# The third layer's expert slots: fetching rows through an inverse table instead of scattering rows to slots

## The edit

`route_slots` now inverts the mapping. For each of the 32 tiles of choices, VectorE makes a one-hot of the slot's place in its tile (128 wide) and a one-hot of its tile (20 wide), the latter multiplied once by the choice's tile number and once by the token's place plus one. 32 accumulated products on TensorE leave, for each slot, the number of the row that belongs in it, or zero. The rows themselves are stored to DRAM in token order during routing, twice, once with each choice's weight. `expert_slots` fetches 20 tiles of 128 rows with indirect DMAs; the transposes of each group of 4 tiles are now placed between the experts, with one PSUM buffer of their own, and the output tiles have 3 buffers in place of 4.

```diff
+            sp.wait_ge(row_ready, 2)
+            for k in range(2):
+                if k:
+                    sp.wait_ge(copied, 1)
+                sp.dma_start(rows[k * TOK:(k + 1) * TOK, :].rearrange("(t p) w -> p t w", p=P), XR[k][:, :, :]).then_inc(rows_set, 16)
...
+            pe.wait_ge(named_set, 2)
+            for n in range(NA):
+                pe.wait_ge(lanes_set, n // 8 + 1)
+                mm = pe.matmul(found[:, :, :].rearrange("p a j -> p (a j)"), atlane[:, n, :],
+                               named[:, n, :, :].rearrange("p a j -> p (a j)"), start=(n == 0), stop=(n == NA - 1))
...
-            step.then_wait(dve, dve.tensor_tensor(slotf[:, :, :], slotf[:, :, :], dump[:, :, :], ALU.subtract))
             step.then_wait(dve, dve.tensor_tensor(slotf[:, :, :], slotf[:, :, :], live[:, :, :], ALU.mult))
-            step.then_wait(dve, dve.scalar_tensor_tensor(idx[:, :, :], slotf[:, :, :], -1.0, dump[:, :, :], ALU.add, ALU.add))
+            step.then_wait(dve, dve.tensor_scalar(spot[:, :], slotf[:, :, :].rearrange("p k t -> p (k t)"), -1.0, None, ALU.add))
+            step.mark(dve.tensor_scalar(lane[:, :], spot[:, :], P - 1, None, ALU.bitwise_and))
+            step.then_wait(dve, dve.tensor_scalar(tile[:, :], spot[:, :], 7, None, ALU.arith_shift_right))
+            step.mark(dve.tensor_copy(lanef[:, :], lane[:, :]))
+            step.then_wait(dve, dve.tensor_copy(tilef[:, :], tile[:, :]))
+            grid = [P, NA, SJ]
+            step.then_wait(dve, dve.tensor_tensor(attile[:, :, :], spread(tilef[:, :], grid),
+                                                  countj[:, :].unsqueeze(1).broadcast_to(grid), ALU.is_equal))
+            dve.tensor_tensor(named[:, :, 0, :], attile[:, :, :], spread(choice[:, :], grid), ALU.mult).then_inc(named_set, 1)
+            dve.tensor_scalar(named[:, :, 1, :], attile[:, :, :], token[:, :], None, ALU.mult).then_inc(named_set, 1)
+            part = [P, 8, P]
+            for q in range(NA // 8):
+                n = slice(8 * q, 8 * q + 8)
+                dve.tensor_tensor(atlane[:, n, :], spread(lanef[:, n], part), lane128[:, :].unsqueeze(1).broadcast_to(part),
+                                  ALU.is_equal).then_inc(lanes_set, 1)
+            dve.wait_ge(found_ready, 1)
+            step.mark(dve.tensor_scalar(blank[:, :], found[:, 1, :], 0.5, None, ALU.is_lt))
+            step.then_wait(dve, dve.tensor_scalar(number[:, :], found[:, 0, :], float(P), None, ALU.mult))
+            step.mark(dve.tensor_tensor(blank[:, :], blank[:, :], spare[:, :], ALU.mult))
+            step.then_wait(dve, dve.tensor_tensor(number[:, :], found[:, 1, :], number[:, :], ALU.add))
+            step.mark(dve.tensor_scalar(source[:, :], number[:, :], -1.0, 0.0, ALU.add, ALU.max))
+            step.then_wait(dve, dve.scalar_tensor_tensor(home[:, :], number[:, :], -1.0, blank[:, :], ALU.add, ALU.add))
...
         @block.gpsimd
         def _(pool):
-            for t in range(TT):
-                for k in range(2):
-                    pool.indirect_dma_start(slots, bass.IndirectOffsetOnAxis(ap=idx[:, k, t:t + 1], axis=0),
-                                            XR[k][:, t, :], None).then_inc(put, 16)
             for j in range(SJ):
-                if j == 0:
-                    pool.wait_ge(home_set, 1)
+                pool.indirect_dma_start(XS[:, j, :], None, rows,
+                                        bass.IndirectOffsetOnAxis(ap=source[:, j:j + 1], axis=0)).then_inc(rows_in[j // 4], 16)
+            for j in range(SJ):
                 pool.wait_ge(out_kept, j + 1)
...
         @block.sync
         def _(sp):
-            sp.wait_ge(put, 16 * 2 * TT)
-            for g in range(SJ // 4):
-                rows = slots[g * 512:(g + 1) * 512, :].rearrange("(j p) w -> p j w", p=P)
-                sp.dma_start(XS[:, 4 * g:4 * g + 4, :], rows).then_inc(rows_in[g], 16)
             sp.wait_ge(sent, 16 * SJ)
...
         @block.tensor
         def _(pe):
-            for g in range(SJ // 4):
-                pe.wait_ge(rows_in[g], 16)
-                if g >= 4:
-                    pe.wait_ge(turn_kept, g - 3)
+            pe.wait_ge(w_in, 16 * 3 * NE)
+
+            def turn_rows(g):
+                pe.wait_ge(rows_in[g], 64)
+                if g:
+                    pe.wait_ge(turn_kept, g)
                 for t in range(4):
-                    mm = pe.transpose(outp[g % 4][:, t, :], XS[:, 4 * g + t, 0:P], ident[:, :])
+                    mm = pe.transpose(turn[:, t, :], XS[:, 4 * g + t, 0:P], ident[:, :])
                 mm.then_inc(turned, 1)
-            pe.wait_ge(w_in, 16 * 3 * NE)
-            pe.wait_ge(turn_kept, SJ // 4)
 
             def up(e):
+                pe.wait_ge(turn_kept, group_of(e) + 1)
...
+            turn_rows(0)
             for e in range(NE):
                 up(e)
+                if e + 1 < NE and group_of(e + 1) > group_of(e):
+                    turn_rows(group_of(e + 1))
                 if e:
                     down(e - 1)
             down(NE - 1)
```

More of the change, by code:

```diff
@@ L1816 @@
 ROW = P + 2
+WROW = P + 1
+NA = 2 * TT
 YROWS = 2 * TOK + SLOTS
@@ L1825, in l2_moe @@
         sb, pb, sem = scope(nc, ctx, "moe")
-        XR = [sb(f"XR{k}", [P, TT, ROW]) for k in range(2)]
-        XS = sb("XS", [P, SJ, ROW])
-        idx = sb("idx", [P, 2, TT], I32)
+        XR = [sb(f"XR{k}", [P, TT, WROW]) for k in range(2)]
+        XS = sb("XS", [P, SJ, WROW])
+        source, home = sb("source", [P, SJ], I32), sb("home", [P, SJ], I32)
         W = {n: sb("W" + n, [P, NE, 512]) for n in ("g", "u", "d")}
-        slots = nc.dram_tensor("moe_slots", (SLOTS + 2 * TOK, ROW), F32, kind="Internal").ap()
+        rows = nc.dram_tensor("moe_rows", (2 * TOK, WROW), F32, kind="Internal").ap()
         Y = nc.dram_tensor("moe_Y", (YROWS, P), F32, kind="Internal").ap()
-        w_in, slots_set, y_set = sem("w_in"), sem("slots_set"), sem("y_set")
+        w_in, rows_set, y_set = sem("w_in"), sem("rows_set"), sem("y_set")
         with ExitStack() as early:
@@ L1839, in l2_moe, with route_slots @@
                                     (same, d["same16"]), (pickrow, d["pickrow"])], (wr, lg))
-            route_slots(nc, d, ident, lg, prio, digits, same, pickrow, XR, XS, idx, W, slots, Y, w_in, slots_set, y_set)
-        expert_slots(nc, x, ident, XR, XS, idx, W, slots, Y, w_in, slots_set, y_set)
-def route_slots(nc, d, ident, lg, prio, digits, same, pickrow, XR, XS, idx, W, slots, Y, w_in, slots_set, y_set):
+            route_slots(nc, d, ident, lg, prio, digits, same, pickrow, XR, XS, source, home, W, rows, Y, w_in, rows_set, y_set)
+        expert_slots(nc, x, ident, XR, XS, source, home, W, rows, Y, w_in, rows_set, y_set)
+def route_slots(nc, d, ident, lg, prio, digits, same, pickrow, XR, XS, source, home, W, rows, Y, w_in, rows_set, y_set):
     R = P // NE
@@ L1858, in route_slots @@
         cnt, flag = sb("cnt", [P, 1]), sb("flag", [P, 1])
-        tokid, dump, base = sb("tokid", [P, TT]), sb("dump", [P, 2, TT]), sb("base", [P, NE])
+        token, choice, base = sb("token", [P, 1]), sb("choice", [P, NA]), sb("base", [P, NE])
+        count128, countj = sb("count128", [P, P]), sb("countj", [P, SJ])
+        lane128 = sb("lane128", [P, P], BF16)
+        spot, lane, tile = (sb(n, [P, NA], I32) for n in ("spot", "lane", "tile"))
+        lanef, tilef = sb("lanef", [P, NA], BF16), sb("tilef", [P, NA])
+        atlane, attile = sb("atlane", [P, NA, P], BF16), sb("attile", [P, NA, SJ])
+        named = sb("named", [P, NA, 2, SJ], BF16)
+        spare, blank, number = sb("spare", [P, SJ]), sb("blank", [P, SJ]), sb("number", [P, SJ])
         kept2, prod2 = sb("kept2", [P, 2, TT, NE]), sb("prod2", [P, 2, TT, NE])
@@ L1868, in route_slots @@
         places = pb("places", [P, 2, TT * NE])
+        found = pb("found", [P, 2, SJ])
         pp, lastp, cutp = places[:, 0, :].rearrange("p (t e) -> p t e", e=NE), places[:, 1, :], votes[:, P:2 * P]
@@ L1873, in route_slots @@
         dve_step, pool_step = sem("dve_step"), sem("pool_step")
-        blank_ready, ids_made = sem("blank_ready"), sem("ids_made")
+        copied, row_ready = sem("copied"), sem("row_ready")
+        lanes_set, named_set, found_ready = sem("lanes_set"), sem("named_set"), sem("found_ready")
         block = ctx.enter_context(nc.Block(no_gpsimd_drain=True))
@@ L1885, in _ @@
                 sp.dma_start(y, zeros[:, :]).then_inc(y_set, 16)
[L1886 to L1889, removed]
+            sp.wait_ge(row_ready, 2)
[3 more added lines that the diff above has]
+                sp.dma_start(rows[k * TOK:(k + 1) * TOK, :].rearrange("(t p) w -> p t w", p=P), XR[k][:, :, :]).then_inc(rows_set, 16)
+            sp.wait_ge(rows_set, 32)
             sp.wait_ge(y_set, 32)
@@ L1896, in _ @@
             step.mark(pool.memset(T[:, :], 0))
[L1897 to L1901, removed]
             step.mark(pool.iota(base[:, :], pattern=[[CAP, NE]], base=0, channel_multiplier=0,
```

(62 more changed lines are left out.)

## The computation

```python
capacity = max(1, int(CF * N / E))
probs = jax.nn.softmax(xf @ router_w.T, axis=-1)
topw, topi = jax.lax.top_k(probs, K)
topw = topw / (topw.sum(-1, keepdims=True) + 1e-06)
...
keep = rank < capacity
pos = jnp.where(keep, rank, capacity)
disp = jnp.zeros((E, capacity + 1, D), x.dtype).at[se, pos].set(xf[st])
disp = disp[:, :capacity]
g = jnp.einsum('ecd,edf->ecf', disp, wg)
u = jnp.einsum('ecd,edf->ecf', disp, wu)
eo = jnp.einsum('ecf,efd->ecd', jax.nn.silu(g) * u, wd)
...
out = jnp.zeros_like(xf).at[st].add(contrib)
```

## Baseline

| what | value |
| --- | --- |
| time, median of 3 | 2020.6 us (2019.37 to 2026.57) |
| time of the profiled execution | 2026.7 us |
| its span in the trace | 2025.0 us |
| busy share of the span: TensorE, VectorE, ScalarE, GpSimd | 76%, 64%, 37%, 43% |
| TensorE busy from 1429 to 1480 us | 4.87 us |
| GpSimd busy from 1429 to 1480 us | 30.89 us |

### Profiler output for the unedited kernel

The page is one execution under the profiler, slowest core; times in us unless marked ns, Lnnn a source line. Parts: engine busy times, 40 slices in busy tenths (PEclk is TensorE's granted clock), DMA queues, the critical chain, the costliest instruction groups (busy, mean ns, idle before and its releaser), DMA issues. The chain is left out here.

```text
span 2025.0 us, 25396 instructions
## 1 busy us (share of the span) xinstructions
PE 1533.3 (76%) x8233; PEld 898.2 (44%) x8233; DVE 1292.2 (64%) x2908; ACT 757.3 (37%) x1151; POOL 878.7 (43%) x574
## 2 busy tenths in 40 slices
PE   3999999999899999998666869552185736767547
PEld 2555455555555555555424546341164212222436
DVE  5567777777577777676675245677124669989514
ACT  1444444444344444544253213210021455445012
POOL 0455665566455566656200400000512028898133
PEclk9899999999999999998878759765587859888658
DMA  1000000000000000000000000005112012211232
GB/s 52 6 6 0 5 5 5 5 5 6 1 6 6 5 5 5 5 0 1 13 0 7 1 6 16 14 7 187 39 40 67 19 36 83 82 64 52 49 120 71
DMA packets 47259, 55.96 MB, mean 28 GB/s; under 512 B 8816, under 2 KB 34696, under 8 KB 46912
## 3 DMA queue, kind: packets, MB, share of 16 engines
q1 hardware_dynamic: 44272, 49.00, 8.0%
q0 software_dynamic: 2912, 6.02, 0.9%
HBM read 42.85 MB, written 12.15 MB: 27 GB/s over the span
## 5 line engine op out<-in xcount | busy, mean ns | idle before, releaser
L486 ACT ACTIVATE l0a_E<-l0a_ring 128x1024 f32<-128x1024 f32 x192 | 150.4, 810 | 185.9 <-DVE l0a_scrap L892 178.8
L384 POOL TENSOR_TENSOR l0a_acc<-l0a_acc,l0a_E 128x1536 f32<-128x1536 f32 (+2 forms) x96 | 201.0, 2093 | 9.1
L2602 PE MATMUL mx_ysum<-mx_hst,main_ident 128*128 128x512 f32 x256 | 143.9, 698 | 50.0 <-POOL mx_hst L2690 43.2
L2703 POOL TENSOR_TENSOR mx_dBu<-mx_XI,mx_BB 128x1024 f32<-128x1024 f32 x64 | 137.6, 2177 | 83.7 <-DVE mx_XI L2766 83.7
L643 PE MATMUL l0a_agg<-l0a_E,l0a_VH 128*64 128x512 f32 (+3 forms) x768 | 150.5, 498 | 0.1
L643 PE MATMUL l0a_agg<-l0a_E,l0a_F 128*64 128x512 f32 (+3 forms) x768 | 148.9, 505 | 0.8 <-ACT l0a_F L447 0.8
L2675 ACT ACTIVATE mx_dA<-mx_DT,mx_A 128x512 f32<-128x512 f32 x128 | 88.2, 690 | 98.8 <-DVE mx_hst L2783 98.8
L887 DVE TENSOR_TENSOR l0a_ring<-l0a_ring,l0a_cap 128x256 f32<-128x256 f32 x128 | 55.0, 430 | 108.6 <-PE l0a_ring L633 108.6
L925 DVE RECIPROCAL l0a_AT<-l0a_RB 128x128 f32<-128x128 f32 x128 | 111.9, 920 | 1.5
L2602 PEld LDWEIGHTS mx_ysum<-mx_hst,main_ident 128*128 128x128 f32 x256 | 53.9, 219 | 120.9 <-POOL mx_hst L2690 61.9
L384 POOL TENSOR_TENSOR l0a_acc<-l0a_E 128x1792 f32<-128x1792 f32 x16 | 64.4, 4024 | 81.0 <-ACT l0a_E L486 81.0
(11 more groups left out here) (493 smaller groups left out, 3764.4 us busy)
## 6 DMA issues: line engine op xcount, KB each, us to landing
mx_BB<-mx_brows SPq DMA_DIRECT2D x32, 512.0 KB, 3.6
me_W<-in_f_w SPq DMA_DIRECT2D x16, 256.0 KB
l0a_wp<-in_wqkv SPq DMA_DIRECT2D x16, 192.0 KB
moe_Wg<-in_f_wg SPq DMA_DIRECT2D x8, 256.0 KB
moe_Wu<-in_f_wu SPq DMA_DIRECT2D x8, 256.0 KB
moe_Wd<-in_f_wd SPq DMA_DIRECT2D x8, 256.0 KB
moe_Y<-rt_zeros SPq DMA_DIRECT2D x2, 1024.0 KB, 11.0
e_back<-moe_Y SPq DMA_DIRECT2D x8, 256.0 KB, 4.7
```

The costliest lines, as they stand in the source:

```text
L384: pool.tensor_tensor(dst, src, E[:, :, ecol[jt]:ecol[jt] + w], ALU.add).then_inc(acc_done, 1)
L486: act.activation(E[:, :, at:at + n], pair(k % 2)[:, :, 0:n], ACT.Exp).then_inc(exp_done, 1)
L2602: mm = pe.matmul(ysum[h][:, c * 512:(c + 1) * 512], ident[:, :], hst[:, k % DEEP, c * 512:(c + 1) * 512], start=(n == 0), stop=(n == NS - ...
L2703: pool.tensor_tensor(dBu[:, k % DEEP, :], du_of(h, b), BB[:, q % 3, :], ALU.mult).then_inc(dBu_ready, 1)
```

## Expected

GpSimd's indirect DMAs were taken to bound the stretch before the first expert, TensorE the experts. First product 32 us earlier, less 4 and about 2 us given back, nets 26 us: 1995 us, 8 times in 10 between 1987 and 2003.

## Measured

The edit saved 1.7% of the run time.

| | before | changed |
| --- | --- | --- |
| median | 2021.13 us (2019.37 to 2026.57, 4 runs) | 1987.04 us (1985.67 to 1994.22, 4 runs) |
| profiled execution, its span | 2026.7 us, 2025.0 us | 1988.37 us, 1986.7 us |
| ratio to before, 95% interval | | 0.9834 [0.9803, 0.9865] |

The kernel is 34 us faster; by the interval, 27 to 40 us. A second set of 5 runs of the changed kernel, beside 9 of the kernel before, gave 1989.49 against 2023.84 us, a ratio of 0.9832 [0.9819, 0.9846].

The account below looks back on a forecast made before the run.

Parts of the forecast that it names:

- the kernel waits for the issue of these DMAs, one every 1.27 us: Between routing and first expert: only GpSimd's 32 scatters move the kernel, 1.27 us each; TensorE waits 50.8 us for rows.
- the first product would come 32 us earlier: First expert's product: 21 us after the slot numbers instead of 53, from 10.5 + 1.8 + 3.8 + 3 + 2.
- The added work to invert the mapping: After the slot numbers, ahead of the scatter's place: VectorE operations with the last TensorE products behind them, estimated at 10.5 us.
- The pause between the two blocks: At the block's end, before the fetches: costs 1.8 us, as before.
- The three issue steps to the fourth fetch: Before the first transposes: only 4 fetches stand ahead, three steps of 1.27 us, 3.8 us.
- its landing: Fetched rows, before the first transposes: about 3 us to land.
- the first group of transposes and its copy: Ahead of the first product: one group takes about 2 us in place of 6.5 for five.
- 6 us would be given back in the experts: Experts: four transpose groups between them, nearly 1 us each, 4 us; first expert meets more low clock, about 2 us.
- the sum is 26 us: Whole kernel: net gain of 26 us, from a first product 32 us earlier less the time given back.
- The way to a slower kernel: Fetches at 5 us each starve TensorE, clock stays low, end near 2050 us; slower by over 0.5%: chance 0.02.

## Review

### Why the prediction was right on the cause and short on the size

**The main cause.** The kernel is 34 us faster (2021.1 to 1987.0 us) because TensorE no longer waits for 32 indirect DMAs issued one after the other before the first expert, but for 4. A scatter of rows to slots can't be overlapped with the experts, as any tile of tokens may hold a row for the first slot; a fetch by slot can, as a group of four tiles is complete by itself. Two parts were measured alone. With TensorE made to wait for all 20 fetches, its wait for rows rose from 10.5 to 29.6 us: 19.1 us of the gain are the overlap of 16 fetches. With 12 idle fetches put ahead of the first group and the overlap kept, it rose to 25.5 us: 15.0 us are the 12 fewer DMAs. With both, it was 44.7 us, and the kernel took 2026.7 us, 4 us more than the kernel before in the same runs.

**That the kernel waits for the issue of these DMAs, one every 1.27 us.** Right. Scatters took 0.96 us each and 0.30 us between them, fetches 0.95 and 0.30. The Trainium skill (DMA: Bandwidth & Descriptors, section "SWDGE vs HWDGE vs iDMA") says that for DMAs issued from GpSimd, direct and indirect, software on that engine computes the descriptors. The traces agree so far as they can: GpSimd is busy 0.95 us for each DMA in either direction. The pace is that of the issue and not of the landing, as a fetched tile landed 2.6 us (median) after its issue while the next ones were already being issued. No run varied the bytes of a row.

**That the first product would come 32 us earlier.** It came 33.0 us earlier. The terms were these. The added work to invert the mapping was put at 10.5 us; it takes 9.3 us, and only 8.5 us of that are added, as 0.9 us of the old work fell away, which the forecast didn't subtract. The pause between the two blocks, from the finished tables to GpSimd's first DMA, took 1.8 us, as forecast (1439.14 to 1440.99). The three issue steps to the fourth fetch took 4.0 us against 3.8, its landing 3.7 us against 3, the first group of transposes and its copy 1.8 us against 2. The four one-hot comparisons of 1024 elements took 4.6 us together, close to the 1.2 us each that had been worked out from operations of 128 and 256 elements of another type. The Trainium skill (VectorE: DVE Perf Modes, section "What auto-detection actually checks") says that an operation on two tensors goes at double rate only if every tensor is 16-bit with a step of 1 or -1. Here all are bf16, but one input is repeated with step 0. The trace agrees: one comparison took 1.22 us against 0.82 us for 640 elements of f32, which is 1.0 ns for each further element, as between the 128 and 256 elements of f32 (0.29 and 0.42 us).

**That 6 us would be given back in the experts.** Too much: it was 3.2 us. From the first product to the next stage, the kernel before took 91.2 us and the changed one 94.4 (93.7 in its second trace). Four groups of transposes were priced at nearly 1 us each from a row at the low clock (1.1 us for a group); at full clock they take 0.60 us each. The first expert does meet more of the low clock: the 7 us in which its first products fall were granted 0.52 in place of 0.65, and this was put at 2 us, but the experts' first products cost 1.0 us more in all. Both together are 3.4 us.

**That the sum is 26 us.** The mechanism was right and the size small: the term that was mis-sized is this give-back, 3.2 us for 6, with 1 us more at the start. The corrected sum is 29.8 us, and the stage measured 29.8 and 30.5 us less in two traces. The median fell by 34 us. The forecast of 1995 us is 8 us above the measured 1987.0, which lies inside the range of 1987 to 2003 by less than 0.1 us; that it lies inside is in part luck, though a second set of runs gave 1989.5 us. About 1.4 us of what stands between 30 and 34 us lie in the fourth layer: from its first transposes to the end it took 62.5 to 62.9 us in all six kernels with fetches, and 64.0 and 64.2 us in the two with scatters, with the clock up sooner in the six, for a reason that no run shows. The stage and this piece make 31.9 us in the second trace, and the time less than before was 34.0 us there, with an interval of 31.2 to 36.6. The rest isn't explained, and isn't clear of the noise. It isn't a steady gain of the mixer, which was 4.8 us shorter in one trace of the changed kernel and 0.6 us in another. The transposes placed between the experts are not the source either: alone in the kernel before they gave a ratio of 1.0002 [0.9985, 1.0019]. The kernel before was traced in one execution only, which had a pause of 5 us in the fourth layer that no other trace has.

**The way to a slower kernel,** that scattered fetches land at several us each and starve TensorE. It did not come about: TensorE waited for no group after the first, and with each of the 16 later fetches issued twice the stage took 115.2 us, as without.

### What to carry to other kernels

Where rows are regrouped through DRAM, ask which side holds the index: a scatter must be complete before any group can be used, a fetch frees its consumer group by group. Inverting the index cost 8.5 us here and took 34 us off the wait (19 by overlap, 15 by 12 fewer DMAs), so count the indirect DMAs ahead of the first consumer. Price work that moves into a busy stretch at that stretch's clock, not at that of the idle stretch where it was measured: a group of transposes took 1.1 us at the low clock and 0.60 us at the full one.

### What the runs showed of the hardware beyond what was expected

Reads and writes of 128 rows with an index per row cost the same to issue: 0.95 and 0.96 us of GpSimd, 0.30 us between two. 16 further fetches during the experts, 36 in place of 20, lengthened nothing (115.2 us against 115.8 and 115.0 us).

The same program moves by some us where nothing was changed: routing's last reduction, which all kernels reach through the same code but for a few instructions, started between 1426.1 and 1432.1 us in the eight traces.

A change in one stage can move the clock in a later one whose code is the same. In the fourth layer, from 3 to 6 us after the first transposes, the granted clock was 0.88 to 0.94 in all six kernels that fetch in the third layer, and 0.50 and 0.61 in the two that scatter; what follows was 1 to 2 us shorter. The cause is open.
